# Attention heads of a fused GNN kernel: the second half's weights scaled on GpSimd, their transposed tiles copied out by the vector engine

## Chip, cores and metric

One Trainium2 chip, eight cores, one program: each core computes one of the eight batch elements and there is no exchange between cores. The metric is the device time of the slowest core, in microseconds (us).

## What is computed

Four pre-normalised graph layers run one after the other on x of shape (8, 1024, 64) with an adjacency matrix of 1024 x 1024. The change is in the third, a graph attention with eight heads and a hidden width of 128:

```python
def gat_layer(x, graph, W, b):
    h = x @ W
    s = jnp.einsum('bnd,bmd->bnm', h, h) * graph
    s = jnp.where(s == 0.0, NEG_INF, s)
    a = jax.nn.softmax(s, axis=2)
    return jnp.einsum('bnm,bmd->bnd', a, h) + b
heads = jax.vmap(lambda W, b: gat_layer(flow_x, graph, W, b))(Wh, bh)
...
x = x + _L2_gnn_ref(h, adj, L2_gnn_Wh, ...)
```

## The kernel before

Each of the five engines has its own hand-written program, stage by stage; engines meet only at semaphores. Nothing is reordered by a tool: the order on an engine is the order in which its function writes the instructions, and an instruction that waits holds up all behind it on that engine.

Since the graph is sparse, the heads stage does not build 1024 x 1024 scores. The nodes are put in groups of 16, each group's neighbours are gathered, and a block of 128 columns holds one group's neighbours against 8 heads x 16 rows on the partitions. There are 32 blocks for each of two halves of the nodes (`par` 0 and 1, called first and second half below), done four at a time (`WIDE`) in eight steps (`STEPS`). In a step s:

- TensorE, `scores(s)`: 16 matmuls for both halves (L1226), then 8 that add the mask, four for the first half and four for the second (L1232), into PSUM banks 0 and 1 or 2 and 3, by turns. It may start when the exponentials of step s-2 are done.
- VectorE, `top(s, par)` (L1414): the negated maximum of each block, from PSUM.
- ScalarE, `weights(s, par)` (L1333): four exponentials with the maximum as bias, from PSUM into `Pb`, each with its sum.
- VectorE, `normalised(s, par)`: the reciprocal of the sums (L1420), then `Pb` times it in place, 128x512 fp32 in SBUF (L1422).
- TensorE, `weights_turned(s, par)` (L1246): four transposes of `Pb` into bank 4 or 5.
- ScalarE, `weights_turned(s, par)` (L1342): copy of that bank into `PT`, in SBUF.
- TensorE, `values(s)` (L1256): 16 matmuls with `PT` of both halves.
- `sums_out(s)`: the result out of PSUM into `OT`, by ScalarE for even s (L1348) and by VectorE for odd s (L1429).

`Pb` and `PT` lie in the storage of `adjM`, the scores are banks of `ps`, the maxima are `nmax`; so they are called in the profile. The order of the work on TensorE is written like this:

```python
scores(0)
for s in range(STEPS + 1):
    if s >= 1:
        weights_turned(s - 1, 1)
    if s + 1 < STEPS:
        scores(s + 1)
    if s < STEPS:
        weights_turned(s, 0)
    if s >= 1:
        values(s - 1)
```

The transposes of the second half of step s-1 thus stand ahead of the scores of step s+1. On VectorE, step s is: normalised(s, 0), top(s+1, 0), normalised(s, 1), top(s+1, 1), and sums_out for odd steps. On ScalarE: weights(s, 0), copy (s-1, 1), weights(s, 1), copy (s, 0), and sums_out for even steps. GpSimd has nothing to do in this stage. It does two multiplications of this kind in the first layer (L410 and L418: 128x640 fp32 in SBUF, one operand a broadcast column).

The stage after it starts on TensorE with L1542, which waits for the last `OT`; SyncE's reload of `adjT` (L1520) waits for the last values.

Of the kernel before, what the change touches and what calls it, by code (L numbers as in the profile page):

```python
# [14 lines left out]
P = 128  # L15
# [68 lines left out]
def gnn_stack(nc, x, adj_t, adj_n, w0, w1, out):  # L84
# [18 lines left out]
    with life:  # L103
# [855 lines left out]
        with ExitStack():  # L959
# [106 lines left out]
            def _(eng):  # L1066
# [41 lines left out]
                def choose(ks):  # L1108
# [19 lines left out]
                  for i in range(2))  # L1128
# [8 lines left out]
        q_ = sems("heads", "split1 rest split2 split3 y y_s y_v gathered xc_s xc_v far_p far_s far_v vt vt_s vt_v "  # L1137
                           "scores top weights inverse normal turned turned_out values ot_s ot_v own odd_n")
        with ExitStack():
            @block.tensor  # L1140
            def _(eng):
# [96 lines left out]
                def weights_turned(s, par):  # L1238
                    eng.wait_ge(q_["normal"], 2 * s + par + 1)
                    if s >= 1:  # L1240
                        eng.wait_ge(q_["turned_out"], 2 * (s - 1) + par + 1)
                    elif par == 0:
                        eng.wait_ge(q_["vt_s"], STEPS // 2)
                        eng.wait_ge(q_["vt_v"], STEPS // 2)
# [5 lines left out]
                def values(s):  # L1250
                    eng.wait_ge(q_["turned_out"], 2 * (s + 1))
                    if s >= 2:
# [41 lines left out]
            def _(eng):  # L1294
# [55 lines left out]
                for s in range(STEPS + 2):  # L1350
                    if s < STEPS:
                        weights(s, 0)
                    if 1 <= s <= STEPS:
                        weights_turned(s - 1, 1)
                    if s < STEPS:
                        weights(s, 1)
                        weights_turned(s, 0)
                    if s >= 2 and s % 2 == 0:
                        sums_out(s - 2)

            @block.vector
            def _(eng):
# [55 lines left out]
                def normalised(s, par):  # L1418
                    eng.wait_ge(q_["weights"], 2 * WIDE * s + WIDE * (par + 1))
                    nc.vector.reciprocal(rz[:, s, par, :], sums[:, s, par, :]).then_inc(q_["inverse"], 1)  # L1420
                    eng.wait_ge(q_["inverse"], 2 * s + par + 1)
                    nc.vector.tensor_tensor(Pb[:, s % 2, par, :, :], Pb[:, s % 2, par, :, :],  # L1422
                                            rz[:, s, par, :].unsqueeze(2).to_broadcast([P, WIDE, COLS]), ALU.mult)\
                        .then_inc(q_["normal"], 1)

# [7 lines left out]
                for s in range(STEPS + 2):  # L1433
                    for par in range(2):
                        if s < STEPS:
                            normalised(s, par)
                        if s + 1 < STEPS:
                            top(s + 1, par)
                    if s >= 2 and s % 2 == 1:
                        sums_out(s - 2)  # L1440
# [542 lines left out]
```

## Time and profile before

| | us |
|---|---|
| time, median of three runs (304.83 to 308.16) | 304.85 |
| time of the profiled execution | 305.3 |
| its span on the slowest core (core 0) | 303.7 |
| spans of the eight cores | 299.4 to 303.7 |
| mean granted TensorE clock of the eight cores | 0.863 to 0.886 |
| heads loop on core 0: first mask matmul to the end of the last copy into OT | 181.66 to 223.55 |

The table says that the profiled execution took 1.6 us more than the span of its slowest core and 0.45 us more than the median. The span is the time from the first to the last instruction; the rest is launch and end. The heads loop is 41.9 of the 303.7 us. The clock is a share of the full 2.4 GHz.

### The profile page before, as it was taken

The page shows a single profiled execution, that of the slowest core. Times are in us where ns is not written, and L with a number is a line of the kernel's source. Part 1 is how long each engine was busy: PE and PEld are TensorE (multiplying, and loading weights), DVE is VectorE, ACT ScalarE, POOL GpSimd, SP SyncE. Part 2 cuts the span into 40 slices and gives each one's busy share as a digit, 9 for nine tenths or more (in the row PEclk, how much of TensorE's full clock was granted, in tenths as well). Part 3 has the DMA queues.
Part 4 walks back from the last instruction along what each step waited for, and adds up shares of the span by engine and source line. Part 5 has one row for each costly group of instructions (what it writes and reads, how often), then busy time and mean ns, then how long its engine had stood idle before and what let it go on. Part 6 is the DMA issues. An engine that isn't in the chain of part 4 may idle for free.

```text
span 303.7 us, 6225 instructions; the slowest of 8 cores (299.4 to 303.7 us)
## 1 busy us (share of the span) xinstructions
PE 240.5 (79%) x2245; PEld 149.9 (49%) x2245; DVE 172.5 (57%) x443; ACT 118.2 (39%) x305; POOL 28.6 (9%) x62
## 2 busy tenths in 40 slices
PE   4759669956573899998999996988679968883492
PEld 4426425643462867667475565877432224462330
DVE  3664737663513378986597236577635658745411
ACT  2231133123213355324322227799835537550100
POOL 4000307543301300000000000000000000000000
PEclk9577857998597569999999997799979999998579
DMA  6993000880000000000000000000039300000001
GB/s 178 310 343 121 0 11 3 138 141 2 0 3 0 0 0 3 0 2 2 0 5 0 2 0 3 0 2 3 1 115 285 154 0 0 4 0 0 2 2 40
DMA packets 2057, 14.26 MB, mean 47 GB/s; under 512 B 224, under 2 KB 224, under 8 KB 736
## 3 DMA queue, kind: packets, MB, share of 16 engines
q1 hardware_dynamic: 1872, 11.64, 12.0%
q0 software_dynamic: 144, 2.10, 4.1%
q8 instruction: 23, 0.38, 0.5%
q14 instruction: 18, 0.15, 0.2%
HBM read 15.57 MB, written 0.26 MB: 52 GB/s over the span
## 4 chain that ended last, share of the span: by engine, by line
PE 47%; DVE 9%; ACT 5%; issue 5%; DVEq 0%; ACTq 0%
PE ps L988 7%; PE ps L1196 7%; PE ps L1542 3%; PE ps L1533 3%; PE ps L216 3%; PE ps L1580 3%; PE ps L1152 3%; DVE Sel L1666 2%; PE ps L1176 2%; PE ps L1246 2%; ACT adjM L1333 2%; PE ps L980 2%; PE ps L1226 2%; PE ps L1256 2%; PE ps L1569 1%
## 5 line engine op out<-in xcount | busy, mean ns | idle before, releaser
L1333 ACT ACTIVATE adjM<-ps,nmax 128x128 f32<-128x128 f32 x64 | 22.7, 385 | 2.1 <-DVE nmax L1414 2.1
L988 PE MATMUL ps<-adjT,hn 128*64 128x256 f32 x192 | 22.6, 395 | 0.0
L1196 PE MATMUL ps<-Sel,p 128*64 128x512 bf16 x192 | 21.3, 380 | 0.0
L988 PEld LDWEIGHTS ps<-adjT,hn 128*64 128x64 f32 x192 | 14.0, 143 | 8.3 <-issue 1.9
L1246 PE MATMUL ps<-ident,adjM 128*128 128x128 f32 x64 | 11.0, 298 | 7.2 <-DVE adjM L1422 7.2
L664 ACT ACTIVATE ee<-zz,neg_one 128x640 f32<-128x640 f32 x8 | 6.6, 826 | 24.1 <-DVE zz L827 24.1
L1651 DVE SCALAR_TENSOR_TENSOR Sel<-Sel 128x512 f32<-128x512 f32 x16 | 10.4, 689 | 9.2 <-ACT Sel L1612 9.2
L1196 PEld LDWEIGHTS ps<-Sel,p 128*64 128x64 bf16 x192 | 10.6, 110 | 9.8 <-issue 0.6
L410 POOL TENSOR_TENSOR dd<-dd,beta 128x640 f32<-128x640 f32 x8 | 10.1, 1256 | 51.9 <-DVE beta L839 27.5
L833 DVE SCALAR_TENSOR_TENSOR ee<-ee,zz 128x640 f32<-128x640 f32 x8 | 10.8, 1349 | 6.9 <-ACT ee L664 6.9
L1333 ACT ACTIVATION_READ_ACCUMULATOR adjM<-ps,nmax 128x1 f32 x64 | 14.5, 226 | 0.0
L1612 ACT ACTIVATE Sel<-ps,w_s 128x512 f32<-128x512 f32 x16 | 10.1, 683 | 10.3 <-PE ps L1542 10.3
L1110 DVE TENSOR_SCALAR Sel<-pos 128x512 bf16<-128x512 bf16 x64 | 13.1, 295 | 0.1
L514 PEld LDWEIGHTS ps<-G,sel 64*128 64x128 bf16 x240 | 8.9, 102 | 7.6 <-issue 7.6
L1414 DVE TENSOR_REDUCE nmax<-ps 128x4 f32<-128x512 f32 x16 | 10.9, 686 | 2.8 <-PE ps L1232 2.8
L1246 PEld LDWEIGHTS ps<-ident,adjM 128*128 128x128 f32 x64 | 7.3, 151 | 9.7 <-issue 9.6
L1422 DVE TENSOR_TENSOR adjM<-adjM,rz 128x512 f32<-128x512 f32 x16 | 11.1, 693 | 1.7
L1342 ACT ACTIVATE adjM<-ps 128x512 f32<-128x512 f32 x16 | 9.7, 604 | 5.7 <-PE ps L1246 5.7
L565 PE MATMUL ps<-ident,ee 128*64 128x128 f32 x160 | 10.7, 294 | 0.9 <-POOL ee L418 0.9
L1533 PE MATMUL ps<-Sel,w_s 128*64 128x512 f32 x32 | 11.0, 616 | 0.4 <-DVE Sel L1651 0.4
L1542 PE MATMUL ps<-OT,w_s 64*128 64x512 f32 x32 | 10.2, 730 | 0.9 <-DVE OT L1429 0.9
L418 POOL TENSOR_TENSOR ee<-ee,wgt 128x640 f32<-128x640 f32 x8 | 10.6, 1329 | 2.2 <-DVE ee L833 2.2
(317 smaller groups left out, 486.8 us busy)
## 6 DMA issues: line engine op xcount, KB each, us to landing
adjT<-adj_t SPq DMA_DIRECT2D x8, 1024.0 KB, 13.1
adj<-adj_n POOLq DMA_DIRECT2D x1, 2048.0 KB, 16.8
w_s<-w SPq DMA_DIRECT2D x1, 1701.0 KB, 21.7
w_s<-w SPq DMA_DIRECT2D x1, 704.5 KB, 7.8
w_s<-w SPq DMA_DIRECT2D x1, 257.0 KB, 3.8
xs<-x SPq DMA_DIRECT2D x1, 256.0 KB, 3.6
out<-adj SPq DMA_DIRECT2D x1, 256.0 KB, 3.2
```

What stands on the lines that cost most here:

```text
L418: nc.gpsimd.tensor_tensor(ee[:, i, :, :], ee[:, i, :, :], wgt[:, i, :].unsqueeze(2).to_broadcast([P, SLOTS, F]), ALU.mult)\
L565: mm = nc.tensor.matmul(b[half(par), 0:P], rows, ident[:, :], start=k == 0, stop=k == SLOTS)
L833: nc.vector.scalar_tensor_tensor(ee[:, t, :, :], ee[:, t, :, :], 1.0, zz[:, t % RING, :, :], ALU.min, ALU.max).then_inc(k_["elu"], 1)
L988: mm = nc.tensor.matmul(hid_in[a][half(par), :], hn[:, q, :], adjT[:, q, at:at + HALF // 2], start=False, stop=q == T - 1, skip_group_chec ...
L1110: nc.vector.tensor_scalar(Sel[:, :, k, :], pos[:, :].rearrange("p (o b) -> p o b", b=8), float(k + 1), None, ALU.is_equal)\
L1196: mm = nc.tensor.matmul(bank[u][half(par), :], part[:, q, :], Sel[:, g0, :, :], start=i == 0 and j == 0, stop=i == TT - 1 and j == 2)
L1246: mm = nc.tensor.transpose(bank[4 + par][:, i * P:(i + 1) * P], Pb[:, s % 2, par, i, :], ident[:, :])
L1333: nc.scalar.activation(Pb[:, s % 2, par, i, :], bank[2 * (s % 2) + par][:, i * COLS:(i + 1) * COLS], ACT.Exp, bias=top_g[:, s, par, i:i + ...
L1414: nc.vector.tensor_reduce(top_g[:, s, par, :], bank[2 * (s % 2) + par].rearrange("p (b c) -> p b c", b=WIDE), X, ALU.max, negate=True).the ...
L1422: nc.vector.tensor_tensor(Pb[:, s % 2, par, :, :], Pb[:, s % 2, par, :, :], rz[:, s, par, :].unsqueeze(2).to_broadcast([P, WIDE, COLS]), A ...
L1533: mm = nc.tensor.matmul(bank[7][half(par), :], w_out[:, h, :], leaky[:, i % 4, :], start=h == 0, stop=h == HEADS - 1)
L1542: nc.tensor.matmul(bank[i % 4], wh[half(par), h, :], OT[half(par), h, :], start=True, stop=True).then_inc(h_["cat"], 1)
```

## The change

It touches only the heads loop. The scaling of the second half's weights moves from VectorE to a new GpSimd program, and the copy of the second half's transposed tiles moves from ScalarE to VectorE, where it is written behind top(s+1, 0) and ahead of the reciprocal of (s, 1). Two semaphores, normal_p and turned_v, carry what the second half signals. The first half stays as it is. The pieces below belong, in this order, to TensorE (weights_turned and values), ScalarE's loop, GpSimd, VectorE (normalised and weights_turned) and VectorE's loop.

```diff
 def weights_turned(s, par):
-    eng.wait_ge(q_["normal"], 2 * s + par + 1)
+    eng.wait_ge(q_["normal"] if par == 0 else q_["normal_p"], s + 1)
     if s >= 1:
-        eng.wait_ge(q_["turned_out"], 2 * (s - 1) + par + 1)
+        eng.wait_ge(q_["turned_out"] if par == 0 else q_["turned_v"], s)
...
 def values(s):
-    eng.wait_ge(q_["turned_out"], 2 * (s + 1))
+    eng.wait_ge(q_["turned_out"], s + 1)
+    eng.wait_ge(q_["turned_v"], s + 1)
...
         if s < STEPS:
             weights(s, 0)
-        if 1 <= s <= STEPS:
-            weights_turned(s - 1, 1)
         if s < STEPS:
             weights(s, 1)
             weights_turned(s, 0)
...
+@block.gpsimd
+def _(eng):
+    for s in range(STEPS):
+        eng.wait_ge(q_["inverse"], 2 * s + 2)
+        nc.gpsimd.tensor_tensor(Pb[:, s % 2, 1, :, :], Pb[:, s % 2, 1, :, :],
+                                rz[:, s, 1, :].unsqueeze(2).to_broadcast([P, WIDE, COLS]), ALU.mult)\
+            .then_inc(q_["normal_p"], 1)
...
 def normalised(s, par):
     eng.wait_ge(q_["weights"], 2 * WIDE * s + WIDE * (par + 1))
     nc.vector.reciprocal(rz[:, s, par, :], sums[:, s, par, :]).then_inc(q_["inverse"], 1)
+    if par == 0:
-    eng.wait_ge(q_["inverse"], 2 * s + par + 1)
-    nc.vector.tensor_tensor(Pb[:, s % 2, par, :, :], Pb[:, s % 2, par, :, :],
-                            rz[:, s, par, :].unsqueeze(2).to_broadcast([P, WIDE, COLS]), ALU.mult)\
-        .then_inc(q_["normal"], 1)
+        eng.wait_ge(q_["inverse"], 2 * s + 1)
+        nc.vector.tensor_tensor(Pb[:, s % 2, par, :, :], Pb[:, s % 2, par, :, :],
+                                rz[:, s, par, :].unsqueeze(2).to_broadcast([P, WIDE, COLS]), ALU.mult)\
+            .then_inc(q_["normal"], 1)
+def weights_turned(s, par):
+    eng.wait_ge(q_["turned"], 2 * s + par + 1)
+    if s >= 2:
+        eng.wait_ge(q_["values"], s - 1)
+    nc.vector.tensor_copy(PT[:, s % 2, par, :, :].rearrange("p b c -> p (b c)"), bank[4 + par])\
+        .then_inc(q_["turned_v"], 1)
...
         if s + 1 < STEPS:
             top(s + 1, par)
+        if 1 <= s <= STEPS and par == 0:
+            weights_turned(s - 1, 1)
```

VectorE, one step in the middle of the loop, before: reciprocal and scaling of the first half, the next step's maximum, reciprocal and scaling of the second half, the next maximum, and in odd steps the result's copy.

```order
L1420 RECIPROCAL rz<-sums 128x4
L1422 TENSOR_TENSOR adjM<-adjM,rz 128x512
L1414 TENSOR_REDUCE nmax<-ps 128x4
L1420 RECIPROCAL rz<-sums 128x4
L1422 TENSOR_TENSOR adjM<-adjM,rz 128x512
L1414 TENSOR_REDUCE nmax<-ps 128x4
L1429 COPY OT<-ps 128x4x32x4
```

VectorE, the same step after (L1427 is the reciprocal, L1430 the scaling, L1421 the maximum, L1438 the new copy, L1444 the result's copy).

```order
L1427 RECIPROCAL rz<-sums 128x4
L1430 TENSOR_TENSOR adjM<-adjM,rz 128x512
L1421 TENSOR_REDUCE nmax<-ps 128x4
L1438 COPY adjM<-ps 128x512
L1427 RECIPROCAL rz<-sums 128x4
L1421 TENSOR_REDUCE nmax<-ps 128x4
L1444 COPY OT<-ps 128x4x32x4
```

The second scaling has gone, and a copy out of PSUM stands between the maximum and the second half's reciprocal. GpSimd, after, from the end of the stage before:

```order
L1062 CAST rep<-ident 128x128 x8
L1360 UNCONDITIONAL_BRANCH
L1364 TENSOR_TENSOR adjM<-adjM,rz 128x512 x8
L1905 UNCONDITIONAL_BRANCH
```

Its eight scalings are all that it does in the loop. ScalarE, an even step with its neighbour, before (L1333 are the exponentials, L1342 the copies of transposed tiles):

```order
L1333 ACTIVATE adjM,sums<-ps,nmax 128x128 x4
L1342 ACTIVATE adjM<-ps 128x512
L1333 ACTIVATE adjM,sums<-ps,nmax 128x128 x4
L1342 ACTIVATE adjM<-ps 128x512
L1348 ACTIVATE OT<-ps 128x4x32x4
L1333 ACTIVATE adjM,sums<-ps,nmax 128x128 x4
```

And after (L1334, L1343 and L1349 are the same three):

```order
L1334 ACTIVATE adjM,sums<-ps,nmax 128x128 x8
L1343 ACTIVATE adjM<-ps 128x512
L1349 ACTIVATE OT<-ps 128x4x32x4
L1334 ACTIVATE adjM,sums<-ps,nmax 128x128 x8
L1343 ACTIVATE adjM<-ps 128x512
```

The eight exponentials of a step now stand together, with one copy behind them. The order on TensorE is unchanged.

## Rows read from the trace of the kernel before

**Rows 1.** The page, busy time of each engine over the whole span.

```profile
PE 240.5 (79%) x2245; PEld 149.9 (49%) x2245; DVE 172.5 (57%) x443; ACT 118.2 (39%) x305; POOL 28.6 (9%) x62
```

**Rows 2.** Windows, core 0, the heads loop: PE, PEld, DVE, ACT, POOL busy, clock, DMA.

```profile
181.66:223.60 41.94, 32.86 (x370) 26.35 (x368) 26.17 (x53) 33.26 (x148) 0.00 (x0) 0.92 0.01 2
```

**Rows 3.** Waits in the heads loop: engine, line waited for, total, times, longest.

```profile
DVE rz L1420 <- ACT adjM L1333: 9.0, 10, 1.5
PE ps L1246 <- DVE adjM L1422: 7.2, 11, 2.3
```

**Rows 4.** Timeline, one step: start, duration, engine, line, what, idle before.

```profile
202.85 0.97 PEld L1226 LDWEIGHTS ps<-adjT,Y 64*128 64x128 f32 x16 [0.17 <-issue]
...
204.45 0.69 DVE L1414 TENSOR_REDUCE nmax<-ps 128x4 f32<-128x512 f32 x1 [0.19 <-PE ps L1232]
...
204.52 0.63 PE L1246 MATMUL ps<-ident,adjM 128*128 128x128 f32 x4
...
205.16 0.18 DVE L1420 RECIPROCAL rz<-sums 128x4 f32<-128x4 f32 x1
205.30 0.60 ACT L1342 ACTIVATE adjM<-ps 128x512 f32<-128x512 f32 x1 [0.23 <-PE ps L1246]
205.45 0.69 DVE L1422 TENSOR_TENSOR adjM<-adjM,rz 128x512 f32<-128x512 f32 x1
...
206.27 0.37 ACT L1333 ACTIVATE adjM<-ps,nmax 128x128 f32<-128x128 f32 x1
...
206.40 0.63 PE L1246 MATMUL ps<-ident,adjM 128*128 128x128 f32 x4 [0.23 <-DVE adjM L1422]
...
206.95 0.97 PEld L1226 LDWEIGHTS ps<-adjT,Y 64*128 64x128 f32 x16 [0.17 <-issue]
...
207.88 0.18 DVE L1420 RECIPROCAL rz<-sums 128x4 f32<-128x4 f32 x1 [1.14 <-ACT adjM L1333]
```

**Rows 5.** Timeline, VectorE, a maximum with a copy out of PSUM behind it.

```profile
210.65 0.69 DVE L1414 TENSOR_REDUCE nmax<-ps 128x4 f32<-128x512 f32 x1
...
211.25 0.68 DVE L1429 COPY OT<-ps 128x512 f32<-128x512 f32 x1
```

**Rows 6.** The chain that ended last, the 16 matmuls of one values group.

```profile
201.04 1.02 PE ps L1256 x16
```

**Rows 7.** Timeline, first layer: GpSimd's multiplication, what releases it and what it releases.

```profile
53.03 0.81 DVE L819 TENSOR_TENSOR dd<-hW,ps 128x640 f32<-128x640 f32 x1
...
54.00 1.25 POOL L410 TENSOR_TENSOR dd<-dd,beta 128x640 f32<-128x640 f32 x1 [0.48 <-DVE dd L819]
...
60.60 1.26 POOL L418 TENSOR_TENSOR ee<-ee,wgt 128x640 f32<-128x640 f32 x1
...
62.11 1.09 PE L565 MATMUL ps<-ident,ee 128*64 128x128 f32 x16 [0.93 <-POOL ee L418]
```

**Rows 8.** First layer: VectorE with two SBUF operands beside GpSimd (timeline, then line L833).

```profile
51.17 1.25 POOL L418 TENSOR_TENSOR ee<-ee,wgt 128x640 f32<-128x640 f32 x1
51.43 1.68 DVE L833 SCALAR_TENSOR_TENSOR ee<-ee,zz 128x640 f32<-128x640 f32 x1 [1.09 <-ACT ee L664]
...
L833 DVE SCALAR_TENSOR_TENSOR ee<-ee,zz x8: 820/1476/1676, 39.1 to 78.0; 128x640 f32<-128x640 f32 x8
```

**Rows 9.** Timeline, the loop's third and fourth scores, and the third step's first maximum.

```profile
188.19 1.79 PEld L1226 LDWEIGHTS ps<-adjT,Y 64*128 64x128 f32 x16 [0.33 <-issue]
...
190.92 0.69 DVE L1414 TENSOR_REDUCE nmax<-ps 128x4 f32<-128x512 f32 x1 [1.22 <-PE ps L1232]
...
194.28 0.97 PEld L1226 LDWEIGHTS ps<-adjT,Y 64*128 64x128 f32 x16 [0.17 <-issue]
```

**Rows 10.** Windows, core 0, in the loop's third step: the clock is third from the end.

```profile
188.00:190.00 2.00, 2.00 (x18) 1.79 (x16) 0.87 (x2) 2.00 (x11) 0.00 (x0) 0.50 0.04 8
```

**Rows 11.** Timeline, the last scores, the last step's first exponential, the loop's last copy.

```profile
211.55 0.97 PEld L1226 LDWEIGHTS ps<-adjT,Y 64*128 64x128 f32 x16 [0.17 <-issue]
...
215.31 0.37 ACT L1333 ACTIVATE adjM<-ps,nmax 128x128 f32<-128x128 f32 x1
...
222.86 0.69 DVE L1429 COPY OT<-ps 128x512 f32<-128x512 f32 x1 [2.48 <-PE ps L1256]
```

More of the change, by code:

```diff
@@ L1137, in gnn_stack @@
         q_ = sems("heads", "split1 rest split2 split3 y y_s y_v gathered xc_s xc_v far_p far_s far_v vt vt_s vt_v "
-                           "scores top weights inverse normal turned turned_out values ot_s ot_v own odd_n")
+                           "scores top weights inverse normal normal_p turned turned_out turned_v values ot_s ot_v own odd_n")
         with ExitStack():
```

## Prediction

> **What bounds the kernel now.** I read the page first, for what is busy: TensorE has 79% of the span, VectorE 57%, ScalarE 39% and GpSimd 9% [rows 1]. That is a mean over stages with different limits, so I cut out the heads loop with the windows view: of 41.94 us ScalarE is busy 33.26, TensorE 32.86, VectorE 26.17 and GpSimd not at all [rows 2]. No engine is full, so the loop is held by hand-offs as well as by work. The waits there say which: VectorE's reciprocal waits 9.0 us for ScalarE's exponentials, and TensorE's transposes wait 7.2 us for VectorE's scaling [rows 3].
>
> Then the timeline of one step. From the start of one scores group (202.85) to the next (206.95) is 4.10 us; the one after it takes 4.60, up to 211.55 [rows 4, 11]. From the fourth scores (194.28) to the last (211.55) four steps take 17.27 us, 4.32 each [rows 9, 11]. Two things could set this step.
>
> The first is ScalarE's own work: eight exponentials, two copies of transposed tiles, and a result's copy in every second step. The change takes one copy of the two off it.
>
> The second is a loop through three engines that comes back to itself in every step, since the transposes of step s-1's second half stand ahead of the scores of step s+1: scores start, to VectorE's first maximum 1.60 (202.85 to 204.45); to the reciprocal of the second half 0.71 (205.16); to its scaling 0.29 (205.45); to its transposes 0.95 (206.40); to the next scores 0.55 (206.95) [rows 4]. The sum is 4.10. In it only the 0.71 holds a wait: behind a maximum the next instruction can start after 0.60 (210.65 to 211.25) [rows 5]. So this loop by itself needs 1.60 + 0.60 + 0.29 + 0.95 + 0.55 = 3.99, and the 0.33 up to 4.32 is what ScalarE adds.
>
> **The change part by part.**
>
> ScalarE loses eight copies. A copy holds it from 205.30 to the next instruction; together with the result's copy behind it that is 0.97 up to 206.27, so 0.49 each [rows 4]. It can save at most the 0.33 a step of above, because then the loop of 3.99 is the limit, if that loop stays as it is. It does not.
>
> The copy, now on VectorE. As the new order of VectorE shows, it stands behind the first maximum and ahead of the reciprocal of the second half. The loop goes through just this place: the maximum waits for the scores, and the reciprocal, whose exponentials will be ready, waits in line behind both. Its slot is that of the copy in rows 5, which is a 128x512 out of PSUM too; it lasts 0.68 as the maximum lasts 0.69, so I give it the maximum's slot, 0.60 [rows 5]. Bounds: 0.60 and 0.68.
>
> The scaling, now on GpSimd. The trace of before has no 128x512 there; it has 128x640 with one broadcast operand at 1.25 [rows 7]. In proportion 512 columns take 1.00; with 0.1 of it fixed they take 1.02, and I use 1.02. Bounds: 0.69, the same work on VectorE [rows 4], and 1.25, the wider work itself. Hand-offs: VectorE to GpSimd 0.16 (53.03 + 0.81 to 54.00), GpSimd to TensorE 0.25 (60.60 + 1.26 to 62.11) [rows 7]. From the reciprocal's start to the transposes there were 0.29 + 0.95 = 1.24 us; now there are 0.18 + 0.16 + 1.02 + 0.25 = 1.61: +0.37.
>
> The Trainium skill (GPSIMD Engine Reference, "Performance versus the Vector engine") says that an elementwise operation with two inputs runs about twice as long on GpSimd as on VectorE, 4497 ns against 2293 for 2048 columns. An estimate from that page is 1.12 for 512 columns; the sum below would then be some 0.6 higher.
>
> The new loop is 1.60 + 0.60 (maximum) + 0.60 (copy) + 1.61 + 0.55 = 4.96 us a step, against 4.32 now. Nothing covers it: each piece waits for the one ahead. VectorE's slot of the dropped scaling comes free behind the reciprocal, where nothing is late.
>
> A second loop runs beside it. values(s-1) now waits for VectorE's copy: 1.60 + 0.60, then copy to TensorE 0.95 (as the scaling to its transposes, the same length and hand-off), values 1.02 [rows 6], transposes 0.55: 4.72. It is the shorter one at 1.02 on GpSimd, and it is the floor if GpSimd is quicker.
>
> The sum, on core 0's trace:
> - Up to the third scores (188.19): the second half's transposes come 0.37 later.
> - Third to fourth scores, before 6.09, at a clock of 0.50, that is 1.2 GHz [rows 9, 10]. Here scores to maximum is 2.73 (188.19 to 190.92); 2.73 + 0.60 + 0.60 + 1.61 + 0.55 = 6.09. No difference.
> - Four steps: 4 x 4.96 = 19.84 against 17.27: +2.57.
> - The last scores to the last first-half exponential: before 3.76 (211.55 to 215.31) [rows 11], since ScalarE was behind. Now ScalarE only waits for the transposes behind the scores, copies, stores a result and goes on, which took 3.42 where it was not late (202.85 to 206.27) [rows 4]: -0.34.
> - From there to the end, before 8.24 (to 222.86 + 0.69) [rows 11]: one ScalarE copy less (-0.49), GpSimd's path (+0.37), and a VectorE copy in the place of ScalarE's, taken as equal: -0.12.
>
> Together 0.37 + 2.57 - 0.34 - 0.12 = +2.5 us. The profiled execution took 305.3, which makes 307.8; it lay 0.45 over the median of 304.85, from which the same sum makes 307.3. I take 307.6. The stages behind are only moved: the stage after starts from the last copy into OT, and the reload of adjT starts with the last values but is needed much later.
>
> **The rivals.**
>
> A, the offload pays: ScalarE is the limit (it is the busiest, rows 2), and VectorE has room for the copy as it was idle 15.8 of 41.94 us. Then the step falls from 4.32 to 3.99 and the time by six steps of 0.33 or 2.0, to 303.3. For it: the 9.0 us in which the reciprocal waits for exponentials [rows 3]. Against it: this needs a second half's reciprocal that is not held by the copy ahead of it. It decides where the copy's input is ready well before the maximum's, as it could then have gone first; in the written order it cannot.
>
> B, GpSimd and VectorE block each other. In the first layer VectorE's operation with two SBUF operands takes 0.82 alone; begun at 51.43 beside GpSimd's (51.17, 1.25 long) it took 1.68, ending 0.69 after GpSimd's end at 52.42 [rows 8]. The scaling of a first half (two SBUF operands) beside GpSimd's scaling of a second half would lose up to 0.86 a step; over seven steps 6.0, to 313.6. Where would they meet? GpSimd ends 0.18 + 0.16 + 1.02 = 1.36 after the second half's reciprocal starts, which is 2.80 after the scores. The next first half's exponentials start 1.67 + 0.78 + 0.49 = 2.94 after the scores (transposes at 204.52, their copy at 205.30, its slot 0.49), their reciprocal 1.61 later (206.27 to 207.88) and the scaling 0.29 after that [rows 4]: 4.84, against GpSimd's end at 4.16. So there are 0.7 us between them, 1.2 with a result's copy, and a slip of this size decides. The Trainium skill has the same rule (SBUF — State Buffer, "Who interferes with whom"): a VectorE instruction with two SBUF inputs and a GpSimd one that reads SBUF exclude each other, and one with at most one SBUF input does not contend. By that rule, with the trace's 0.69 after GpSimd's end, the maximum and the PSUM copy are free.
>
> C, the clock. TensorE's busy share of a step falls with the longer step, and in the third step it ran at 1.2 GHz, taking 6.09 for a step [rows 9, 10]. Should further steps run so, each takes about 6.1 where I have 4.96. One more makes 308.7, three 311.0.
>
> D, GpSimd is as quick as VectorE. Then the second loop holds, 4.72 a step: 4 x 0.24 less, and 0.33 less at both ends, 306.0.
>
> **How the numbers follow.** My forecast (a step of 4.8 to 5.2, GpSimd between 0.9 and 1.25) gets 0.64; A 0.08; B 0.06; C with one step or more 0.14; D 0.08. With GpSimd at 1.25 the sum is 0.23 x 6 higher, 309.0. The range goes from 305.0, below D and leaving A out, to 310.8, in C. Over 2% (about what a measurement of this kernel can tell from no change) is below 298.8 or above 311.0. No case gives the first, so 0.02; B and the worse part of C give the second, 0.11; within it 0.87. I expect a loss of 0.9%, which five rounds may show but which is within the bound.
>
> **What would show it.** In the changed profile: scores starts 4.9 to 5.0 apart from the fourth to the last, every step alike, no longer by turns 4.1 and 4.6; the copy right behind the first maximum (0.60), the reciprocal right behind the copy; GpSimd's scaling 1.02 long; a wait of TensorE's transposes for GpSimd in each step, and one of values for VectorE of about 0.8 (0.60 + 0.95 from the maximum, less the 0.75 in which TensorE still has masks and transposes to do); ScalarE idle over a microsecond a step; VectorE's first-half scaling at 0.69, not longer. I am wrong if the step is near 4.0 (A), if the first-half scaling goes over 1 us (B), or if the granted clock in the loop falls under 0.9 of that of before (C).

## The result: 0.75% slower, and the profile after

The changed kernel takes 1.0075 times as long as the kernel before (95% interval 1.0048 to 1.0102): a median of 308.31 us over 20 runs against 306.36 over 20. On 306.36 the ratio is +2.3 us, the interval +1.5 to +3.1. The forecast was a sum of +2.5 us and a time of 307.6. Ratios are of fast executions alone; the profiled execution of the last kernel in the table below was a slow one, with core 6 at a clock of 0.84, so its cores 0 to 3 are read.

The page, the heads loop in the windows view and the waits from 182 to 226 us, on the slowest core of the profiled execution (core 5), answer to [rows 1 to 3]:

```profile
PE 244.4 (79%) x2245; PEld 153.8 (50%) x2245; DVE 171.3 (56%) x443; ACT 114.3 (37%) x297; POOL 36.9 (12%) x70
```

```profile
183.89:228.21 44.32, 31.81 (x363) 25.47 (x360) 25.03 (x53) 29.34 (x140) 8.31 (x8) 0.92 0.01 2
```

```profile
ACT adjM L1343 <- PE ps L1246: 10.6, 8, 2.5
DVE rz L1427 <- ACT adjM L1334: 9.4, 8, 2.0
...
DVE nmax L1421 <- PE ps L1232: 6.7, 7, 1.6
...
PE ps L1257 <- DVE adjM L1438: 5.0, 6, 1.0
...
PE ps L1246 <- POOL adjM L1364: 1.3, 2, 1.0
```

ScalarE lost its eight copies (33.26 to 29.34 us busy) and got nothing for it: it now waits 10.6 us for transposes. The values wait 5.0 us for VectorE's copy in this window, and 6.2 in seven waits up to the loop's end at 228.21. GpSimd is busy 8.31 us, and the view blames it for only 1.3 us of waiting; the experiments show why that is too little.

The timeline of one step, which answers to [rows 4] (start, duration, engine, line, what):

```profile
206.36 1.16 PE L1226 MATMUL ps<-adjT,Y 64*128 64x128 f32 x16
...
207.92 0.60 PE L1246 MATMUL ps<-ident,adjM 128*128 128x128 f32 x4
207.96 0.69 DVE L1421 TENSOR_REDUCE nmax<-ps 128x4 f32<-128x512 f32 x1 [1.19 <-PE ps L1232]
208.57 0.68 DVE L1438 COPY adjM<-ps 128x512 f32<-128x512 f32 x1
208.68 0.60 ACT L1343 ACTIVATE adjM<-ps 128x512 f32<-128x512 f32 x1 [1.58 <-PE ps L1246]
209.17 0.17 DVE L1427 RECIPROCAL rz<-sums 128x4 f32<-128x4 f32 x1
...
209.48 1.04 POOL L1364 TENSOR_TENSOR adjM<-adjM,rz 128x512 f32<-128x512 f32 x1 [3.94 <-DVE rz L1427]
209.50 1.09 PE L1257 MATMUL ps<-adjM,adjT 128*64 128x128 f32 x16 [0.98 <-DVE adjM L1438]
...
210.77 0.63 PE L1246 MATMUL ps<-ident,adjM 128*128 128x128 f32 x4 [0.17 <-issue]
...
211.33 1.16 PE L1226 MATMUL ps<-adjT,Y 64*128 64x128 f32 x16
```

Read it as a chain: scores to maximum 1.60, maximum to copy 0.61, copy to reciprocal 0.60, reciprocal to GpSimd 0.31, GpSimd to transposes 1.29, transposes to the next scores 0.56. That is 4.97, and the next step starts 4.97 after this one. From the fourth scores to the last, all four steps on all eight cores last 4.97 or 4.98 (core 5 runs from 196.41 to 216.30, 19.89 in four steps).

The whole loop, counted from the first scores to the end of the last copy into OT, took 43.0 us before (the median of eight cores; on core 0 from 180.57 to 223.55) and 45.9 after: +2.9. The interval of the timing holds it. The spans of the two profiled executions differ by more, 4.3, because the loop on the slowest core began 1.7 us later (182.30 on core 5 against 180.57 on core 0): the first scores start anywhere from 176.6 to 180.6 on the eight cores before and from 177.5 to 182.3 after, in stages that are the same code. So below I compare the loop, and the ratio with its interval.

What follows the loop took 79.9 us before and after (median of the cores), but not because nothing changed there. From the loop's end to the last layer's 32 adjacency matmuls it took 65.0 us before and 64.3 after, and those matmuls took 9.0 before and 9.4 after. The first 4 us behind the loop, core 0 before and core 5 after (the granted clock is third from the end of a row):

```profile
223.55:227.55 4.00, 3.85 (x9) 1.42 (x10) 1.42 (x4) 1.66 (x3) 0.00 (x0) 0.57 0.58 199
228.22:232.22 4.00, 3.03 (x11) 1.16 (x12) 2.00 (x5) 2.42 (x4) 0.00 (x0) 1.00 0.57 201
```

So the kernel before ran the start of its next stage at 0.57 of the full clock, and the changed one at 1.00; later the difference came back. That the two nearly cancel is luck, and in some of the experiments they don't.

### The profile page after: what moved, and what is told of

It reads as the page before. It is cut to its first block, busy times and chain, and to the rows that moved or that the text cites. A ratio compares the mean times of both kernels' runs of the same rounds, so it can differ in the third digit from the quotient of the medians.

```text
span 308.0 us, 6233 instructions; the slowest of 8 cores (303.6 to 308.0 us)
## 1 busy us (share of the span) xinstructions
PE 244.4 (79%) x2245; PEld 153.8 (50%) x2245; DVE 171.3 (56%) x443; ACT 114.3 (37%) x297; POOL 36.9 (12%) x70
## 4 chain that ended last, share of the span: by engine, by line
PE 49%; DVE 9%; issue 4%; ACT 3%; POOL 1%; DVEq 0%; ACTq 0%; POOLq 0%
PE ps L988 7%; PE ps L1196 7%; PE ps L216 3%; PE ps L1550 3%; PE ps L1226 3%; PE ps L1597 3%; PE ps L1246 3%; PE ps L1152 3%; PE ps L1559 2%; DVE Sel L1683 2%; PE ps L1176 2%; PE ps L1257 2%; PE ps L980 2%; DVE adjM L1438 1%; PE ps L1232 1%
## 5 line engine op out<-in xcount | busy, mean ns | idle before, releaser
L1334 ACT ACTIVATE adjM<-ps,nmax 128x128 f32<-128x128 f32 x64 | 22.5, 389 | 2.1 <-DVE nmax L1421 2.1
L1364 POOL TENSOR_TENSOR adjM<-adjM,rz 128x512 f32<-128x512 f32 x8 | 8.3, 1039 | 112.3 <-DVE rz L1427 112.3
L1196 PEld LDWEIGHTS ps<-Sel,p 128*64 128x64 bf16 x192 | 10.6, 110 | 9.8 <-issue 0.6
L1246 PE MATMUL ps<-ident,adjM 128*128 128x128 f32 x64 | 10.9, 296 | 5.6 <-DVE adjM L1430 3.3
L1334 ACT ACTIVATION_READ_ACCUMULATOR adjM<-ps,nmax 128x1 f32 x64 | 14.7, 230 | 0.0
L833 DVE SCALAR_TENSOR_TENSOR ee<-ee,zz 128x640 f32<-128x640 f32 x8 | 10.8, 1349 | 6.9 <-ACT ee L664 6.9
L1421 DVE TENSOR_REDUCE nmax<-ps 128x4 f32<-128x512 f32 x16 | 10.7, 676 | 6.7 <-PE ps L1232 6.7
L1629 ACT ACTIVATE Sel<-ps,w_s 128x512 f32<-128x512 f32 x16 | 10.0, 685 | 11.3 <-PE ps L1559 11.3
L514 PEld LDWEIGHTS ps<-G,sel 64*128 64x128 bf16 x240 | 10.3, 110 | 7.7 <-issue 7.7
L1257 PE MATMUL ps<-adjM,adjT 128*64 128x128 f32 x128 | 8.9, 281 | 6.2 <-DVE adjM L1438 6.2
L565 PE MATMUL ps<-ident,ee 128*64 128x128 f32 x160 | 13.4, 340 | 0.0
L565 PEld LDWEIGHTS ps<-ident,ee 128*64 128x64 f32 x160 | 12.3, 178 | 0.5 <-issue 0.2
L514 PE MATMUL ps<-G,sel 64*128 64x64 bf16 x240 | 11.4, 213 | 0.0
L1257 PEld LDWEIGHTS ps<-adjM,adjT 128*64 128x64 f32 x128 | 7.2, 140 | 8.0 <-issue 8.0
```

Of the source, the lines that this page charges most:

```text
L514: mm = nc.tensor.matmul(dst, sel[half(par), k, columns_of(tt)], G[half(par), j, 0:F], start=j == 0, stop=j == 2)
L565: mm = nc.tensor.matmul(b[half(par), 0:P], rows, ident[:, :], start=k == 0, stop=k == SLOTS)
L833: nc.vector.scalar_tensor_tensor(ee[:, t, :, :], ee[:, t, :, :], 1.0, zz[:, t % RING, :, :], ALU.min, ALU.max).then_inc(k_["elu"], 1)
L1196: mm = nc.tensor.matmul(bank[u][half(par), :], part[:, q, :], Sel[:, g0, :, :], start=i == 0 and j == 0, stop=i == TT - 1 and j == 2)
L1246: mm = nc.tensor.transpose(bank[4 + par][:, i * P:(i + 1) * P], Pb[:, s % 2, par, i, :], ident[:, :])
L1257: mm = nc.tensor.matmul(bank[6 + s % 2][half(par), i * P:(i + 1) * P], Vc[:, s * WIDE + i, half(par)], PT[:, s % 2, par, i, :], start=True ...
```

## The experiments

Theory 1 is that of the prediction: a loop through scores, maximum, copy, reciprocal, GpSimd and transposes that closes once a step, with a second one through the values behind it. The others are that GpSimd's longer scaling is the whole loss wherever it stands, and that the late copy, for which the values wait, is. All edits are to the changed kernel, unless it says otherwise. The table is the summary: steps are those from the fourth scores to the last, as seen on core 2 except where noted; the loop is the median of the eight cores. "Copies reordered" means the order that is shown at the end of this section.

| kernel | steps, us | loop, us | ratio to before |
|---|---|---|---|
| before (core 0) | 4.05, 4.52, 4.10, 4.60 | 43.0 | 1 |
| the change | 4.97, 4.98, 4.97, 4.97 | 45.9 | 1.0075 (1.0048 to 1.0102) |
| copy only | 4.65, 4.76, 4.75, 5.11 | 44.3 | 1.0062 (1.0031 to 1.0093) |
| GpSimd only | 4.43, 4.52, 4.49, 4.49 | 43.8 | 1.0007 (0.9974 to 1.0040) |
| GpSimd on half the columns | 4.65, 4.75, 4.76, 4.75 | 44.5 | 0.9984 (0.9957 to 1.0012) |
| GpSimd on the first half | 4.65, 4.76, 4.75, 4.76 | 46.0 | 1.0085 (1.0052 to 1.0118) |
| copy ahead of the maximum | 4.48, 4.67, 4.38, 4.77 | 45.5 | 1.0088 (1.0060 to 1.0116) |
| more of GpSimd's work beside VectorE | 5.03, 5.04, 5.04, 5.03 | 46.3 | 1.0082 (1.0051 to 1.0113) |
| before, ScalarE's order alone | 3.99, 4.19, 4.08, 4.18 | 42.6 | 0.9984 (0.9950 to 1.0019) |
| copies reordered, GpSimd on the second half | 4.41, 4.37, 4.38, 4.37 | 42.6 | 0.9996 (0.9960 to 1.0033) |
| copies reordered, GpSimd on the first half | 3.99, 4.00, 4.08, 3.98 | 39.4 | 0.9898 (0.9853 to 0.9943) |
| copies reordered, no GpSimd | 3.99, 4.00, 4.16, 3.98 | 39.7 to 40.8 (cores 0 to 3) | 0.9900 (0.9860 to 0.9939) |

**One part alone: the copy.**

```diff
-                    if par == 0:
-                        ...
+                    eng.wait_ge(q_["inverse"], 2 * s + par + 1)
+                    nc.vector.tensor_tensor(Pb[:, s % 2, par, :, :], Pb[:, s % 2, par, :, :], ...)\
+                        .then_inc(q_["normal" if par == 0 else "normal_p"], 1)
-            @block.gpsimd
-            ...
```

> The copy of the second half's transposed tiles on VectorE as in the change, both scalings left on VectorE; GpSimd has no work in the loop. Theory 1 (two loops that close once a step): without GpSimd the loop through the reciprocal is 1.60 + 0.60 + 0.60 + 0.29 + 0.95 + 0.55 = 4.59 us, and the loop through the values, 1.60 + 0.60 + 0.94 + 1.03 + 0.56 = 4.73, is the longer one; steps of 4.73 and about +1.9 us against the kernel before. Theory 2 (GpSimd's slower scaling is the whole loss, the copy is free since VectorE has room): steps of 4.3 or less, the time of the kernel before or up to 2 us under it.

The ratio is 1.0062, or +1.9 us (+0.9 to +2.8); the loop 44.3, +1.3. The copy is not free: with no GpSimd in the loop most of the loss remains. Timeline of one step, core 2:

```profile
202.47 1.16 PE L1226 MATMUL ps<-adjT,Y 64*128 64x128 f32 x16
...
204.08 0.69 DVE L1413 TENSOR_REDUCE nmax<-ps 128x4 f32<-128x512 f32 x1 [0.51 <-PE ps L1232]
204.69 0.68 DVE L1429 COPY adjM<-ps 128x512 f32<-128x512 f32 x1
...
205.55 0.69 DVE L1421 TENSOR_TENSOR adjM<-adjM,rz 128x512 f32<-128x512 f32 x1
205.62 1.09 PE L1257 MATMUL ps<-adjM,adjT 128*64 128x128 f32 x16 [0.98 <-DVE adjM L1429]
...
206.64 0.66 PE L1246 MATMUL ps<-ident,adjM 128*128 128x128 f32 x4
...
207.23 1.16 PE L1226 MATMUL ps<-adjT,Y 64*128 64x128 f32 x16
```

The transposes at 206.64 stand right behind the values, with no wait for the scaling, which would have let them go at 205.55 + 0.95 = 206.50. So the steps are those of the loop through the values: 1.61, 0.61, 0.93, 1.02 and 0.59, or 4.76. One step of the four, 5.11, is the odd one out on all eight cores: its maximum starts 0.86 behind the masks (208.32 to 209.18) where it is 0.51 in the step above. Why is open. Theory 2 is out.

**The other part alone: GpSimd.**

```diff
-                        if 1 <= s <= STEPS and par == 0:
-                            weights_turned(s - 1, 1)
```

on VectorE, with the copy back on ScalarE between its two groups of exponentials.

> Only the scaling of the second half on GpSimd; the copy stays on ScalarE in its old place. Theory 1: the loop through GpSimd is 1.60 + 0.60 + 1.60 + 0.56 = 4.36 us, and ScalarE's hold on the kernel before stays, so the steps lie at about 4.45 to 4.6 and the time at +1.3 to +1.5 us; the two parts of the change don't simply add up to the whole. Theory 2 (GpSimd is the whole loss): the loss of the full change, +2.3. Theory 3 (the values, which wait for the late copy, are the whole loss): no difference from the kernel before.

1.0007, +0.2 us (-0.8 to +1.2); the loop +0.8. The steps are 4.43 to 4.52, near the 4.45 to 4.6 expected, and 0.16 over the 4.32 of before. The expected +1.3 to +1.5 was too high, its lower end just outside the interval. The loop is 0.5 to 0.7 under what I had written; the rest lies behind the loop, where this kernel took 78.9 us against 79.9 before, nearly all of it ahead of the last layer's matmuls (64.0 against 65.0). The time alone would fit theory 3; the steps, 0.16 longer on average with the copy in its old place, do not. Copy and GpSimd cost 1.3 and 0.8 in the loop, 2.1 together, and the change costs 2.9. They don't add up. In the sums of the loops the kernel before has 0.33 a step of slack (4.32 against 3.99), which hides a part of whichever comes first: alone the copy costs a step 0.43 (4.75, without the odd step) and GpSimd 0.16, together 0.65, while in the loop through the reciprocal they are 0.60 and 0.37. For GpSimd the runs show it: 0.16 here, and 0.37 in a kernel without that slack, at the end of this section. For the copy it is argued from the sums.

**Half of GpSimd's work.** The second half's other 64 columns of each block stay unscaled.

```diff
-                    nc.gpsimd.tensor_tensor(Pb[:, s % 2, 1, :, :], Pb[:, s % 2, 1, :, :],
-                                            rz[:, s, 1, :].unsqueeze(2).to_broadcast([P, WIDE, COLS]), ALU.mult)\
+                    nc.gpsimd.tensor_tensor(Pb[:, s % 2, 1, :, 0:64], Pb[:, s % 2, 1, :, 0:64],
+                                            rz[:, s, 1, :].unsqueeze(2).to_broadcast([P, WIDE, 64]), ALU.mult)\
```

> The full change with a smaller piece of work: GpSimd scales only the first 64 of the 128 columns of each block of the second half (256 of 512 columns). The other columns of the second half's weights stay unscaled. GpSimd's scaling should take about 0.55 to 0.6 us instead of 1.04. Theory 1: the loop through GpSimd shrinks by 0.45 to 4.5, and the loop through the values holds the step at 4.73 to 4.76, so only 0.22 a step comes back; heads loop about 44.5, time +1.2 to +1.9. Theory 2 (GpSimd's duration is the whole loss): 0.45 a step comes back, steps of 4.5, the time at 0 or +0.5.

Timeline of one step, core 2:

```profile
200.14 0.61 POOL L1364 TENSOR_TENSOR adjM<-adjM,rz 128x256 f32<-128x256 f32 x1 [4.04 <-DVE rz L1427]
200.16 1.10 PE L1257 MATMUL ps<-adjM,adjT 128*64 128x128 f32 x16 [0.98 <-DVE adjM L1438]
201.19 0.66 PE L1246 MATMUL ps<-ident,adjM 128*128 128x128 f32 x4
```

GpSimd is done at 200.75, yet the transposes start at 201.19, right behind the values, which began at 200.16 after 0.98 of waiting for the copy. Taking 0.43 off GpSimd gave back 0.22 a step, as the second loop says. In the full change the same place reads: values 209.50, GpSimd to 210.52, transposes at 210.77, which is 1.27 behind the values' start where it is 1.03 here. So GpSimd holds the transposes by 0.24 beyond the values, although the wait shows as "issue" of 0.17. The steps and the loop (44.5) are as expected, the time is not: 0.9984 where +1.2 to +1.9 was written. Its loop equals that of the copy alone within 0.2 us; what follows the loop took 79.0 us here (median of the cores) and 79.9 there and in the change. The traces say where that 0.9 us lies. Up to the last layer's 32 adjacency matmuls (L216) this kernel and the change both take 64.3 us; the 32 matmuls then take 8.6 here and 9.4 there (medians). Their rows in the windows view, core 2 of the change and core 0 of this kernel:

```profile
288.45:297.87 9.42, 9.42 (x32) 3.03 (x32) 1.35 (x2) 0.00 (x0) 0.00 (x0) 0.75 0.01 2
285.80:294.38 8.58, 8.58 (x32) 2.80 (x32) 1.34 (x2) 0.00 (x0) 0.00 (x0) 0.82 0.01 2
```

The same matmuls run at a granted clock of 0.82 instead of 0.75. So nearly all of the 0.9 us against the change is one of the clock, in a stage 60 us behind the loop whose code is the same. Against the copy alone the matmuls' median accounts for a smaller part (8.9, with 8.5 to 10.1 on its cores). The experiment settles the step; the time can't.

**The halves exchanged.** GpSimd waits for `2 * s + 1` and scales `Pb[:, s % 2, 0]`, VectorE the second half.

```diff
-                    eng.wait_ge(q_["inverse"], 2 * s + 2)
-                    nc.gpsimd.tensor_tensor(Pb[:, s % 2, 1, :, :], ...)
+                    eng.wait_ge(q_["inverse"], 2 * s + 1)
+                    nc.gpsimd.tensor_tensor(Pb[:, s % 2, 0, :, :], ...)
...
-                    if par == 0:
+                    if par == 1:
```

> The full change, but with the halves exchanged in one respect: GpSimd scales the first half's weights and VectorE the second half's; the copies stay as in the change. The amount of work on each engine is the same as in the change. Theory 1 (place, not amount): the transposes of the first half stand behind the next scores and can wait for GpSimd, so GpSimd leaves the loop; the loop through the values, 4.73 to 4.76 us, sets the step as in the experiment with the copy alone, and the heads loop takes 44.1 to 44.9 us against 45.9 in the full change; time +1.2 to +1.9 against before. Theory 2 (a scaling on GpSimd costs its longer duration wherever it stands): the time of the full change, +2.3, or more, since VectorE then also scales beside GpSimd.

Steps of 4.65 to 4.76: with the same work on every engine, GpSimd has left the loop. But the ratio is 1.0085, +2.6 us, and the loop 46.0, where theory 1 had said 44.1 to 44.9. The windows of its end say why (core 2; the clock is third from the end of a row):

```profile
212.00:214.00 2.00, 1.38 (x19) 1.24 (x20) 1.74 (x4) 1.67 (x7) 0.00 (x0) 1.00 0.01 4
214.00:216.00 2.00, 0.30 (x3) 0.06 (x1) 0.86 (x2) 2.00 (x14) 0.76 (x1) 1.00 0.00 0
216.00:218.00 2.00, 1.47 (x18) 1.34 (x20) 1.47 (x3) 0.80 (x3) 0.28 (x1) 0.90 0.00 0
218.00:220.00 2.00, 1.64 (x10) 0.91 (x6) 0.18 (x1) 0.60 (x1) 0.00 (x0) 0.50 0.00 0
220.00:222.00 2.00, 1.24 (x12) 1.27 (x14) 0.51 (x1) 0.00 (x0) 0.00 (x0) 0.50 0.00 0
```

After a stretch in which TensorE was busy 0.30 of 2 us, the granted clock falls to 0.50 (1.2 GHz) and stays there to the loop's end. From the last scores to the end it took 14.1 us, against 11.9 in the change, where the clock stayed at 1.00. On core 7 of the same execution the clock stayed at 1.00 too; there the end took 12.3, and the loop 44.1, inside the expected range. A stretch of little work does not decide it alone. On core 0 of the kernel before it looks like this, and the clock holds:

```profile
215.55:217.55 2.00, 0.25 (x3) 0.01 (x1) 0.52 (x2) 2.00 (x12) 0.00 (x0) 1.00 0.00 0
```

The step was foreseen and the clock in the last microseconds was not; that theory 2 had named the right time, the full change's +2.3 or more, is for this other cause. GpSimd's longer scaling, which theory 2 expects in the steps wherever it stands, is not there: they are those of the copy alone.

**The copy ahead of the maximum.**

```diff
                         if s < STEPS:
                             normalised(s, par)
+                        if 1 <= s <= STEPS and par == 0:
+                            weights_turned(s - 1, 1)
                         if s + 1 < STEPS:
                             top(s + 1, par)
-                        if 1 <= s <= STEPS and par == 0:
-                            weights_turned(s - 1, 1)
```

> The full change with one line moved: VectorE copies the second half's transposed tiles ahead of the next step's first maximum instead of behind it. Theory 1: the copy falls into VectorE's wait for the scores, so it leaves both loops; the GpSimd loop of 4.36 us is left in one step, and in the other about 4.9, since ScalarE's copy of the first half waits for transposes that come late in that step. Mean 4.63, time +1.5 to +1.7 us against before. Theory 3 (values waiting for the copy are the whole loss): time of the kernel before or less.

The steps fall from 4.97 to a mean of 4.57 (4.63 expected), and yet the ratio is 1.0088, or +2.7 us (+1.8 to +3.6), where theory 1 had +1.5 to +1.7. The end again: 13.3 us from the last scores on, with these windows (core 2), where the change took 11.9 at full clock:

```profile
212.00:218.00 6.00, 3.42 (x41) 2.56 (x40) 2.98 (x8) 4.47 (x19) 2.08 (x2) 0.98 0.00 1
218.00:220.00 2.00, 1.13 (x5) 0.71 (x4) 0.57 (x1) 0.60 (x1) 0.00 (x0) 0.50 0.00 0
220.00:222.00 2.00, 1.63 (x16) 1.60 (x16) 0.12 (x1) 0.00 (x0) 0.00 (x0) 0.50 0.00 0
222.00:224.00 2.00, 1.05 (x6) 0.53 (x4) 0.82 (x2) 0.00 (x0) 0.00 (x0) 0.50 0.38 66
```

The clock fell on all eight cores here, so that it is the comparison with the change, and not with another core, that puts the 1.3 us down to it. Theory 3 is out all the same: but for one wait of 1.1 us at the loop's end the values no longer wait for the copy, and the steps are still above the 4.32 of before.

**The kernel before with ScalarE's order alone changed.** This asks what held the kernel before: amount or place.

```diff
                     if s < STEPS:
                         weights(s, 0)
                     if 1 <= s <= STEPS:
-                        weights_turned(s - 1, 1)
+                        weights_turned(s - 1, 0)
                     if s < STEPS:
                         weights(s, 1)
-                        weights_turned(s, 0)
+                    if 1 <= s <= STEPS:
+                        weights_turned(s - 1, 1)
```

> The kernel before, with ScalarE's order alone changed: exponentials of the first half, then the copy of the first half's tiles of the step before, exponentials of the second half, then the copy of the second half's. Nothing on VectorE or GpSimd differs. Theory 1: ScalarE no longer waits for transposes that stand behind the next scores, so the loop of 3.99 us through scores, maximum, reciprocal, scaling and transposes sets the step; steps of 4.0 to 4.2, time -1.6 us. Rival (ScalarE is held by its amount of work, not by its place in line): steps stay at 4.1 and 4.6 by turns and the time is that of the kernel before.

It was place, for two thirds of the 0.33: with every copy still on ScalarE the steps go from 4.32 to 4.11. The time, 0.9984 (-1.5 to +0.6 us), does not show it: on five cores the end took 12.5 to 12.6 us with the clock at 0.50 and 0.66 in two of its windows, and the loop was 42.6 to 42.8; on the other three it took 11.3 to 11.4 and the loop was 40.5 to 40.6. Only 1.2 of the 2.1 us between the two groups is the end: the third to the fourth scores took 6.1 on the five cores and 5.0 to 5.1 on the three. That stretch is partly at a clock of 0.50 in every kernel, and its length varies with the clock between cores (in the kernel before, 6.1 on six cores and 5.1 on two).

**GpSimd and VectorE at the same time.** One more multiplication behind GpSimd's scaling, in all steps but the last, on `zT`, whose values nothing reads afterwards:

```diff
+                    if s >= 1:
+                        eng.wait_ge(q_["beside"], s)
...
+                    if s + 1 < STEPS:
+                        z = zT[:, :].rearrange("p (b c) -> p b c", b=WIDE)
+                        nc.gpsimd.tensor_tensor(z, z, rz[:, s, 1, :].unsqueeze(2).to_broadcast([P, WIDE, COLS]),
+                                                ALU.mult).then_inc(q_["beside"], 1)
```

> The full change with one more multiplication of 128x512 on GpSimd behind its scaling in each step but the last, on a tile that nothing reads afterwards. It is there to lie beside VectorE's scaling of the next first half, which starts by turns 1.9 and 2.4 us after the second half's reciprocal, while GpSimd is now busy until about 2.4 after it. If two instructions with two SBUF operands exclude each other as in the first layer, VectorE's scaling lasts 1.1 to 1.2 us in every second step (ending 0.69 after GpSimd) and 0.69 in the others; if they don't, 0.69 in all. Theory 1: this scaling has 0.9 us of room before its transposes' turn, so the steps stay 4.97 and the time is that of the full change; the price of the collision in this place is nothing.

Timeline, core 2, two steps:

```profile
199.88 1.04 POOL L1372 TENSOR_TENSOR zT<-zT,rz 128x512 f32<-128x512 f32 x1
...
200.89 0.69 DVE L1437 TENSOR_TENSOR adjM<-adjM,rz 128x512 f32<-128x512 f32 x1
...
204.91 1.04 POOL L1372 TENSOR_TENSOR zT<-zT,rz 128x512 f32<-128x512 f32 x1
...
205.43 1.07 DVE L1437 TENSOR_TENSOR adjM<-adjM,rz 128x512 f32<-128x512 f32 x1
```

At 200.89 GpSimd is at its end (200.92) and VectorE's scaling lasts 0.69. At 205.43 GpSimd runs to 205.95, and the scaling lasts 1.07 (1.1 to 1.2 expected), to 206.50: 0.55 after GpSimd's end, the picture of [rows 8] with a smaller tile. The steps went from 4.97 to 5.03, where 4.97 was expected, and in both kinds of step alike, so that it is not the collision. The hand-off to GpSimd has the difference: 0.21 (203.54 + 0.17 to 203.92) instead of 0.14; that this comes from the one more wait ahead of the scaling is my reading. So the collision is real, it costs the instruction 0.38, and in this place it costs the step nothing.

**The copies reordered.** Three kernels keep the second half's copy on VectorE, ahead of the maximum, and have on ScalarE the copy of the first half's tiles of the step before between the two groups of exponentials:

```diff
                     if s < STEPS:
                         weights(s, 0)
+                    if 1 <= s <= STEPS:
+                        weights_turned(s - 1, 0)
                     if s < STEPS:
                         weights(s, 1)
-                        weights_turned(s, 0)
```

They differ in who scales: GpSimd the first half, VectorE both halves, or GpSimd the second half, in the order of the three texts.

> A version meant to beat both: GpSimd scales the first half, VectorE copies the second half's tiles ahead of the next first maximum, ScalarE copies the first half's tiles of the step before between its two groups of exponentials. Theory 1: neither GpSimd nor a copy stands in the loop of 3.99 us any more, and ScalarE has only 3.5 us of work a step; steps of 4.0 to 4.1. Heads loop 40.3 where the clock holds, 42.3 where it falls in the loop's last us; against 43.0 before, time -0.7 to -2.5 us. Rival (GpSimd's scaling and VectorE's exclude each other, both have two SBUF operands, and here they can meet): one of the two lasts 1.3 to 1.7 us instead of 0.69 or 1.04, steps of 4.5 or more, no gain.

> The same order of copies as in the version meant to beat both, but with both scalings on VectorE and nothing on GpSimd. Theory 1: the step is again 4.0 to 4.2 (VectorE's own work comes to 3.9), so GpSimd brings at most 0.1 a step and the heads loop lies at 40.7 to 42.7; time -0.5 to -2 us. Rival (VectorE has too much work without GpSimd): steps of 4.4 or more and the time of the kernel before.

> The order of copies of the faster version, but with GpSimd scaling the second half as in the change. Against the version with both scalings on VectorE only GpSimd's place differs. Theory 1: GpSimd's longer path, 1.04 + 0.14 + 0.25 + 0.17 = 1.60 against 0.29 + 0.95 = 1.24, is the one difference in the loop of 3.99, so every step lasts 4.35 to 4.38, the heads loop 41.5 to 43, 2 us over the version with GpSimd on the first half; time -1 to +0.3 us against before. Theory 2 (the order of the copies makes the whole difference and GpSimd is harmless anywhere): steps of 4.0.

The first is 1.0% faster than before (-1.7 to -4.5 us). Its timeline, core 2:

```profile
197.39 1.16 PE L1226 MATMUL ps<-adjT,Y 64*128 64x128 f32 x16
197.69 0.17 DVE L1428 RECIPROCAL rz<-sums 128x4 f32<-128x4 f32 x1
197.77 0.66 DVE L1439 COPY adjM<-ps 128x512 f32<-128x512 f32 x1
198.00 1.04 POOL L1365 TENSOR_TENSOR adjM<-adjM,rz 128x512 f32<-128x512 f32 x1 [3.18 <-DVE rz L1428]
...
198.99 0.69 DVE L1422 TENSOR_REDUCE nmax<-ps 128x4 f32<-128x512 f32 x1 [0.56 <-PE ps L1232]
...
199.60 0.17 DVE L1428 RECIPROCAL rz<-sums 128x4 f32<-128x4 f32 x1
```

The copy at 197.77 lies in VectorE's wait for the scores, and the second half's reciprocal comes 0.61 behind the maximum. The third kernel, GpSimd on the second half, has steps of 4.38 (4.35 to 4.38 expected) and a time within the range that was written: against 4.01 in the mean, GpSimd's place costs 0.37 a step, just the +0.37 of the prediction's hand-offs. The second, without GpSimd, is as fast as the first within the intervals (0.9900 and 0.9898). So the gain needs no GpSimd; scaling there brings nothing that these runs can tell. It is not the order's alone either: the second kernel differs from the one before in the order of the copies and in having one of them on VectorE. The order alone, with all copies on ScalarE, gave steps of 4.11 and a loop of 40.5 to 40.6 on the cores where the clock held at the end; with the copy on VectorE the cores of the second kernel with a like third step (5.1) took 39.7 to 39.8.

Both faster kernels gained more than expected (-3.1 us each, where -0.7 to -2.5 and -0.5 to -2 were written). In the first the loop is 3.6 us shorter, and the four steps are only 1.2 of it: the third to the fourth scores took 4.9 instead of 6.1, in the stretch that is partly at 1.2 GHz, and the end 10.9 us on all cores instead of 12.0. The rival of the first kernel, that GpSimd's and VectorE's scalings exclude each other, was not met: on core 2 GpSimd's stayed at 1.04 and VectorE's at 0.69, and the two did not overlap.

## Why the prediction was right, and where it was off

- That no engine is full and a loop through three engines sets the step, 3.99 by itself: shown by the two faster kernels, which reach it (3.98 to 4.00 in three of four steps).
- That the copy enters this loop by its place on VectorE: shown by the copy alone, and by the steps that fall from 4.97 to 4.57 when one line is moved.
- GpSimd's scaling at 1.02: measured 1.04. Its path +0.37: measured +0.37 (4.38 against 4.01). The Trainium skill (GPSIMD Engine Reference, "Performance versus the Vector engine") gives 4497 ns for 2048 columns, about twice VectorE's time, and the estimate from it was 1.12. The trace says 1.04, 1.5 times VectorE's 0.69.
- The new step of 4.96: measured 4.97. The second loop at 4.72: measured 4.75, as the floor with half of GpSimd's work.
- The sum in the loop, +2.5: measured +2.9, the terms on core 5 being +0.39 at the start (forecast 0.37), +0.01 from the third to the fourth scores (0; +0.10 on core 0), +2.62 (2.57), -0.19 (-0.34) and +0.10 at the end (-0.12). Two terms were mis-sized. From the last scores to the exponential it took 3.57 instead of 3.42, since ScalarE's copy there starts 1.04 behind its transposes (217.86 to 218.90) and not 0.78; why, no experiment asked. At the end VectorE's copy hands over to TensorE in 0.94 (225.38 to 226.32) where ScalarE's took 0.85, which I had taken as equal, and the exponentials' saving came to 0.39, not 0.49, as the reciprocal stood behind the copy.
- That the stages behind are only moved: true in the sum (79.9 and 79.9 us) and not in its parts. Up to the last layer's matmuls the changed kernel gained 0.7 us, most of it directly behind the loop at a clock of 1.00 instead of 0.57, and in those matmuls it lost 0.5. So a part of the forecast's closeness in the time, +2.5 against +2.3, is luck; in the loop it was 0.4 short.
- A sign that did not come: I had said that the transposes would wait for GpSimd in each step. The waits view has two such waits. The values, held up by the copy, end just before GpSimd releases the transposes, and what is left reads as "issue". The values' own wait is 0.98, not 0.8.
- Rival A, that the offload pays: nothing of it in this order of instructions. The kernels with the copies reordered reach its steps, 4.01 and 4.03, and one of them with no GpSimd, so that it takes the copies' places and not the scaling on GpSimd. Rival B: the collision exists and did not occur (VectorE's scaling stayed at 0.69, and began by turns 0.54 and 1.02 us behind GpSimd's end, where 0.7 and 1.2 were forecast), and where it was brought about it was harmless; its price of 0.86 was over twice the 0.38 that it cost the instruction there, and did not reach the step. Rival C: the clock did not change in the changed kernel's loop (0.92 before and after), but it decided the time of several experiments, at the loop's end and behind it, where I had not looked for it. Rival D: half of GpSimd's work gave its step, 4.75 for 4.72.

## What to carry to other kernels

When a piece of work moves to a less busy engine, look at what stands behind it in that engine's line before you look at how busy the engine is: a copy of 0.6 us put ahead of a reciprocal cost more than it freed, and the same copy one place earlier lay in a wait and left a loop of 3.99 as it was. Add up the loop that closes once a step, from a row to the same row of the next step, for each candidate; the longest one is the step, and a part that is not in it can grow, even from 0.69 to 1.07, without being seen. And ask first what the order gives without the extra engine: here a gain of 1.0% needed the copies in another order, one of them on VectorE, and nothing of GpSimd. Last, when a time and the steps of a loop disagree by a microsecond, read the granted clock behind the loop before you look for a cost in it.

## What the runs showed of the hardware that I had not expected

- GpSimd's multiplication with a broadcast operand took 0.61 us for 256 columns, 1.04 for 512 and 1.25 for 640 [rows 7]: an estimate from the first two is 1.7 ns a column and 0.18 fixed, which gives 1.25 at 640.
- A copy out of PSUM on VectorE beside GpSimd's scaling slows neither. In the kernel with the copies reordered and GpSimd on the first half, core 2:

```profile
201.71 0.69 DVE L1439 COPY adjM<-ps 128x512 f32<-128x512 f32 x1
201.76 1.04 POOL L1365 TENSOR_TENSOR adjM<-adjM,rz 128x512 f32<-128x512 f32 x1 [2.72 <-DVE rz L1428]
```

  By the rule of the Trainium skill (SBUF — State Buffer, "Who interferes with whom"), a VectorE instruction with at most one SBUF input, outside the modes that use two ports, does not contend with GpSimd, and one with two SBUF inputs does contend with a GpSimd instruction that reads SBUF. The two rows agree with the first, and the scaling that took 1.07 instead of 0.69 agrees with the second.
- The clock can fall at a loop's end, and take more there than a change in the loop's steps gives. TensorE's granted clock fell to 0.50 in the last microseconds of the loop on all cores with the copy ahead of the maximum, on seven with the halves exchanged, on five with ScalarE's order alone, on two with GpSimd alone, and on two (cores 1 and 6) in the kernel before, while in the slower changed kernel it stayed at 1.00 on all. Between cores of one execution, whose steps are alike, the end with the lower clock was 1.0 us (GpSimd alone) to 1.8 us longer (14.1 against 12.3 with the halves exchanged, 13.8 against 12.0 before). What decides which of the two happens is not shown.
